# Two second-pass units per cycle while the attention ends, slots freed in fours, and two output buffers

## The edit

Cycles 128 to 136 take two units of the second pass each, so that 18 units run on three operand buffers and nine cycles fewer follow. The slots that the last block of scores leaves free are ordered so that slots 0 to 3 come free first, then 4 to 7, then 8 to 11. The first three loads, and all others, have another order of buffers, and the third is issued four cycles sooner. Output rows go by turns to `hn` and `oT`, each with a semaphore of its own for its stores.

```diff
@@ -39,8 +39,9 @@
     VU = 8
     TWO = VU * len(VISITS)
     LOADS2 = TWO // LU
-    CYCLES = ONE + TWO
-    TAIL = 9
+    TAIL_CYCLES = 9
+    TAIL = 2 * TAIL_CYCLES
+    CYCLES = ONE + TWO - TAIL_CYCLES
 
     ENDS = {}
     for v, (c, h, kind) in enumerate(VISITS):
@@ -79,7 +80,7 @@
         oT = sb("oT", [P, ROWS])
         xb_all = sb("xb", [P, 2, CT, D])
         hn = sb("hn", [P, CT, D])
-        outb = hn
+        outb = [hn[:, :, :], oT[:, :].rearrange("p (j d) -> p j d", j=CT)]
         xw_new = sb("xw_new", [P, 2, CT, D], f32r)
         bias_sb = sb("bias_sb", [P, D])
         ident = sb("ident", [P, P])
@@ -149,7 +150,7 @@
         h2_raw = sem("h2_raw"); h2T_ok = sem("h2T_ok"); xw_raw = sem("xw_raw"); xw_hi_ok = sem("xw_hi_ok")
         xw_lo_ok = sem("xw_lo_ok"); xw_kept = sem("xw_kept"); xw_back = [sem(f"xw_back{i}") for i in range(2)]
         loaded2 = [sem(f"loaded2_{i}") for i in range(5)]
-        z_hi_ok = sem("z_hi_ok"); z_ok = sem("z_ok"); out_ready = sem("out_ready"); stored = sem("stored")
+        z_hi_ok = sem("z_hi_ok"); z_ok = sem("z_ok"); out_ready = sem("out_ready"); stored = [sem(f"stored{i}") for i in range(2)]
 
         def wait(eng, s, value):
 
@@ -167,13 +168,23 @@
         spare = [8, 9, 10, 11]
         for b in range(1, 16):
             before = slot_of[-1]
-            freed = [before[j][0] for j in range(4)]
+
+            freed = [before[j][0] for j in (0, 3, 1, 2)]
             slot_of.append([[spare[0], spare[1]], [spare[2], spare[3]], [freed[0], freed[1]], [freed[2], freed[3]]])
             spare = [before[j][1] for j in range(4)]
 
         def unit_of(n):
 
             return n // 16, n // 8 % 2, n % 8
+
+        def second_units(n):
+
+
+            if n < ONE:
+                return [n - ONE]
+            if n < ONE + TAIL_CYCLES:
+                return [2 * (n - ONE), 2 * (n - ONE) + 1]
+            return [n - ONE + TAIL_CYCLES]
 
         def ring_of(y):
 
@@ -184,9 +195,9 @@
             return (y - TAIL) % 4, y - 4
 
 
-        buf_of, prior = [0, 1, 0], [None, None, 0]
-        for m in range(3, LOADS2):
-            buf_of.append((2, 3, 4, 1, 0)[(m - 3) % 5])
+        buf_of, prior = [], []
+        for m in range(LOADS2):
+            buf_of.append((0, 1, 2, 0, 1, 3, 4)[m] if m < 7 else (2, 0, 1, 3, 4)[(m - 7) % 5])
             same = [k for k in range(m) if buf_of[k] == buf_of[m]]
             prior.append(same[-1] if same else None)
         load_number = [sum(buf_of[k] == buf_of[m] for k in range(m + 1)) for m in range(LOADS2)]
@@ -251,10 +262,11 @@
                     sp.wait_ge(kept[i], 16 * ((last - i) // NT + 1))
                 if prior[m] is not None:
                     sp.wait_ge(lo_dve, LU * prior[m] + LU)
-                elif m < 2:
+                elif buf_of[m] < 2:
                     sp.wait_ge(adj_turned, ONE - LU + LU * m)
                 else:
-                    sp.wait_ge(p_turned, ONE)
+
+                    sp.wait_ge(p_turned, {2: ONE - GB, 3: ONE - GB // 2, 4: ONE}[buf_of[m]])
                 sp.dma_start(loaded[buf_of[m]], adjT[c, g, m % 2]).then_inc(loaded2[buf_of[m]], 16)
 
             def load_x1(i):
@@ -288,12 +300,11 @@
                     load2(0)
                 if n == 126:
                     load2(1)
+                if n == 128:
+                    load2(2)
                 if n == 130:
                     xw_half(1)
-                if n == 132:
-                    load2(2)
-                if n == 136:
-                    for m in (3, 4, 5, 6, 7):
+                    for m in range(3, 10):
                         load2(m)
                 if n >= 0 and n % 16 == 8 and n < ONE:
                     load_rows(n // 16)
@@ -301,7 +312,7 @@
                     keep_xw(n // 16 - 2)
                 if n >= 16 and n % 16 == 15:
                     keep_rows(n // 16 - 1)
-            for m in range(8, LOADS2):
+            for m in range(10, LOADS2):
                 load2(m)
                 if m == 24:
                     load_x1(0)
@@ -310,7 +321,8 @@
                     load_x1(2 + (m - 42) // 4)
             for i in (6, 7):
                 load_x1(i)
-            sp.wait_ge(stored, 16 * NQ * BLOCKS)
+            for i in range(2):
+                sp.wait_ge(stored[i], 16 * NQ * BLOCKS // 2)
 
         @block.gpsimd
         def _(pool):
@@ -557,8 +569,8 @@
                 else:
                     i = k - 8
                     dve.wait_ge(xb_in[i % 2], 16 * NQ * 4 + 16 * (i // 2 + 1))
-                    wait(dve, stored, 16 * NQ * i)
-                    nc.vector.tensor_tensor(outb[:, :, :], ps, xb_all[:, i % 2], ALU.add).then_inc(out_ready, 1)
+                    wait(dve, stored[i % 2], 16 * NQ * (i // 2))
+                    nc.vector.tensor_tensor(outb[i % 2], ps, xb_all[:, i % 2], ALU.add).then_inc(out_ready, 1)
 
             for n in range(-TURN_AHEAD, CYCLES + 4):
                 if 0 <= n < ONE:
@@ -616,11 +628,11 @@
                         query_low(c + 2)
                 if 0 <= n - TR_LAG < ONE:
                     prob_low(n - TR_LAG)
-                y = n - ONE
-                if 0 <= y + 1 < TWO:
-                    low2(y + 1)
-                if y - 2 in done_at:
-                    rows_done(done_at[y - 2][0])
+                for y in second_units(n):
+                    if 0 <= y + 1 < TWO:
+                        low2(y + 1)
+                    if y - 2 in done_at:
+                        rows_done(done_at[y - 2][0])
 
         @block.scalar
         def _(act):
@@ -769,7 +781,7 @@
                     act.wait_ge(out_ready, k - 7)
                     for q in range(NQ):
                         dst = out.rearrange("(h q j k s) d -> h q k s j d", h=2, q=NQ, j=CT, k=4)[c // 4, q, c % 4]
-                        act.dma_start(dst, outb[SQ * q:SQ * (q + 1)]).then_inc(stored, 16)
+                        act.dma_start(dst, outb[k % 2][SQ * q:SQ * (q + 1)]).then_inc(stored[k % 2], 16)
 
             for n in range(-1, CYCLES + 4):
                 if n >= 16 and n % 16 == 0 and n <= ONE:
@@ -812,15 +824,15 @@
                     x_std(1)
                 if 0 <= c < BLOCKS and at == 11:
                     std2(c)
-                y = n - ONE
-                if 0 <= y + 2 < TWO:
-                    high2(y + 2)
-                if y in done_at:
-                    take2(done_at[y][0])
-                if y - 1 in done_at:
-                    rows_high(done_at[y - 1][0])
-                if y - 3 in done_at:
-                    store(done_at[y - 3][0])
+                for y in second_units(n):
+                    if 0 <= y + 2 < TWO:
+                        high2(y + 2)
+                    if y in done_at:
+                        take2(done_at[y][0])
+                    if y - 1 in done_at:
+                        rows_high(done_at[y - 1][0])
+                    if y - 3 in done_at:
+                        store(done_at[y - 3][0])
 
         @block.tensor
         def _(pe):
@@ -1012,13 +1024,14 @@
                     pe.wait_ge(acc_out, c + 1)
                     wait(pe, xw_lo_ok, c)
                     turn_rows(0)
-                y = n - ONE
-                if y - 1 in done_at:
-                    rows2(done_at[y - 1][0])
                 if n < ONE:
                     unit(n)
-                elif y < TWO:
-                    unit2(y)
+                else:
+                    for y in second_units(n):
+                        if y - 1 in done_at:
+                            rows2(done_at[y - 1][0])
+                        if y < TWO:
+                            unit2(y)
                 if n == 2:
                     pe.wait_ge(late_in, 16 * LATE_LOADS)
                     pe.wait_ge(srow_ok, 4)
```

## The computation

```python
h = jnp.maximum(_layernorm(x, axis=-1), 0.0)
# layer 0
H_l = h @ W_l
H_r = h @ W_r
beta = jax.nn.softmax(H_l @ H_r.T, axis=-1)
O = (beta @ h) @ W_h @ W_g
x = x + adj @ h + gamma * O
# layer 1
h = jnp.maximum(_layernorm(x, axis=-1), 0.0)
xw = h @ weight
scale = jnp.sum(d_list * filt * d_list, axis=0)
x = x + adj @ (scale[:, None] * (adj @ xw)) + bias
```

## Where the time went without the edit

| what | value |
|---|---|
| median of 3 runs | 1132.6 us (1127.48 to 1132.68) |
| the profiled execution, its span | 1134.83 us, 1133.0 us |
| PE busy over the span | 1061.4 us (94%) |
| DVE, ACT busy | 849.1 us (75%), 716.1 us (63%) |
| stretch 740 to 760 us, PE busy | 16.03 of 20 us |
| stretch 780 to 840 us, PE busy, data moved | 60.00 of 60 us, 395 to 428 GB/s |
| stretch 1090 to 1100 us, PE busy, granted clock | 3.58 of 10 us, 0.58 |
| DMA from the store's issue to landing, after 1000 us | 1.6 / 5.2 / 19.6 us (least, median, most) |

### Its profile

How to read it: one execution, slowest core, us unless ns; L and a number is a source line. 1 busy time by engine, 2 the same in 40 slices (tenths; PEclk the granted TensorE clock), 3 DMA queues, 4 the chain that set the end, 5 groups by cost and what they waited for, 6 DMA issues and landing times.

```text
span 1133.0 us, 14523 instructions
## 1 busy us (share of the span) xinstructions
PE 1061.4 (94%) x5248; PEld 875.4 (77%) x5248; DVE 849.1 (75%) x1203; ACT 716.1 (63%) x905; POOL 323.9 (29%) x147
## 2 busy tenths in 40 slices
PE   3679999999999999999999999988999999999968
PEld 2468887887887887887887887766888888888756
DVE  4867878878878878778778778558886666688856
ACT  3666666566666666666666656547885555577745
POOL 1454444444444445444444444101000000000000
PEclk9989999999999999999999999999999999999989
DMA  9858877877877887886886797449998676699961
GB/s 206 233 163 217 211 198 202 207 211 197 214 211 194 218 221 183 216 225 182 209 229 186 200 236 263 166 162 427 430 384 313 251 286 245 229 367 405 377 252 38
DMA packets 120663, 270.93 MB, mean 239 GB/s; under 512 B 7952, under 2 KB 94736, under 8 KB 113168
## 3 DMA queue, kind: packets, MB, share of 16 engines
q1 hardware_dynamic: 113952, 267.41, 76.5%
q10 hardware_dynamic: 6640, 2.59, 1.0%
HBM read 195.00 MB, written 74.97 MB: 238 GB/s over the span
## 4 chain that ended last, share of the span: by engine, by line
PE 81%; DVE 10%; issue 3%; DMA 2%; ACT 2%; POOL 1%; ACTq 1%; SPq 0%; DVEq 0%; POOLq 0%
PE bank L874 13%; PE bank L885 9%; PE bank L898 5%; PE bank L980 5%; PE bank L982 5%; PE bank L981 5%; PE bank L900 5%; PE bank L899 5%; PE bank L985 5%; PE bank L987 4%; PE bank L913 4%; PE bank L986 4%; PE bank L915 4%; PE bank L914 4%; DVE probT L461 2%
## 5 line engine op out<-in xcount | busy, mean ns | idle before, releaser
L326 POOL TENSOR_TENSOR asplit<-turned,asplit 128x1024 fp32r<-128x1024 f32 x128 | 307.1, 2399 | 373.3 <-ACT asplit L679 373.3
L683 ACT ACTIVATE probT<-bank 128x1024 fp32r<-128x1024 f32 x128 | 131.5, 1027 | 252.7 <-PE bank L885 252.7
L437 DVE TENSOR_SCALAR_CACHE_REDUCE slots<-bank 128x1024 f32<-128x1024 f32 x128 | 156.5, 1222 | 85.8 <-PE bank L874 85.8
L461 DVE TENSOR_TENSOR probT<-bank,probT 128x1024 fp32r<-128x1024 f32 x128 | 156.3, 1221 | 78.6 <-ACT probT L683 77.2
L874 PE MATMUL bank<-keys,qsplit 128*128 128x512 f32 x768 | 202.3, 399 | 5.8 <-DVE keys L391 2.5
L874 PEld LDWEIGHTS bank<-keys,qsplit 128*128 128x128 f32 x768 | 143.3, 190 | 37.6 <-DVE slots L437 3.2
L457 DVE STREAM_TRANSPOSE turned<-adj_raw 128x1024 f32<-128x1024 f32 x128 | 158.9, 1242 | 0.3 <-issue 0.3
L692 ACT ACTIVATE slots<-slots,small 128x1024 f32<-128x1024 f32 x128 | 146.3, 1143 | 1.6 <-DVE small L444 1.5
L679 ACT ACTIVATE asplit<-turned 128x1024 fp32r<-128x1024 f32 x128 | 134.2, 1049 | 9.2 <-DVE turned L457 4.7
L885 PEld LDWEIGHTS bank<-ident,slots 128*128 128x128 f32 x1024 | 120.3, 141 | 17.1 <-issue 0.2
L885 PE MATMUL bank<-ident,slots 128*128 128x128 f32 x1024 | 133.4, 273 | 0.0
(11 more groups left out here) (153 smaller groups left out, 1784.1 us busy)
## 6 DMA issues: line engine op xcount, KB each, us to landing
slots<-adjT SPq DMA_DIRECT2D x33, 2048.0 KB, 10.1
adj_raw<-in_adj_dram SPq DMA_DIRECT2D x128, 512.0 KB, 8.4
adjT<-turned SPq DMA_DIRECT2D x128, 512.0 KB, 4.7
adj_raw<-adjT SPq DMA_DIRECT2D x23, 2048.0 KB, 9.9
xw_dram<-xw_new SPq DMA_DIRECT2D x14, 256.0 KB, 8.1
slots<-in_x_dram SPq DMA_DIRECT2D x8, 256.0 KB, 8.1
xb<-in_x_dram SPq DMA_DIRECT2D x32, 64.0 KB, 2.6
x_dram<-xb SPq DMA_DIRECT2D x8, 256.0 KB, 5.3
```

The source lines that it names most:

```text
L326: nc.gpsimd.tensor_tensor(a_lo[n % 2], turned[n % NT], a_hi[n % 2].bitcast(f32), ALU.subtract)\
L437: nc.vector.tensor_scalar(slot[slot_of[b][j][i]], sco_ps[:, :], -1.0, None, ALU.mult, ALU.min, accum_out=pmin[:, v:v + 1]).then_inc(sco_ou ...
L461: nc.vector.tensor_tensor(pT_lo, pT_ps[:, :], pT_hi.bitcast(f32), ALU.subtract).then_inc(pT_lo_ok, 1)
```

## Timing with the edit

Run time went up by 0.77%.

| kernel | runs | median us | least to most |
|---|---|---|---|
| before | 7 | 1127.48 | 1120.95 to 1133.90 |
| after | 7 | 1135.99 | 1134.93 to 1136.93 |

The changed kernel takes 1.0077 times the time of the kernel before, 95% interval 1.0039 to 1.0114: it is slower. The two profiled executions hide this. The one before took 1134.83 us (span 1133.0 us), near the slow end of its kernel; the one after took 1134.93 us (span 1133.1 us). Both traces have to be read for where the time lies, not for how much it is.

The account below looks back on a forecast made before the run. TensorE was taken to set the time, with only its idle time able to change. 1132.6 + 9.4 - 11.6 = 1130.4 us, stated as 1131.0 us because some removed wait might return; range 1125.0 to 1138.0 us.

Parts of the forecast that it names:

- Both mechanisms: Longer cycles at the attention's end, net +9.4 us, and the removed wait for the output store at the end, -11.6 us.
- the ring at the attention's end: Attention's last cycles, TensorE to ScalarE to VectorE and back: 4.91 us each, forecast 7.45 us with a second unit.
- The ring's cost, less what nine later cycles give back: Attention's end: eight cycles +20.3 us, the ninth +1.4 us, less 12.3 us for nine units leaving later; net about +9.4 us.
- Eight such cycles cost 20.3 us more: Attention's end: eight two-unit cycles at 7.45 us instead of 4.91 us, gaining VectorE's 1.15 us step and 1.39 us of matmuls.
- The store's wait: Kernel's end: VectorE waits 10.27 us for the output buffer's store, TensorE idles 9.08 us; removal put at -11.6 us.
- this wait should go, worth 9.1 + 2.5 = -11.6 us: Kernel's end: two output buffers remove 9.1 us of TensorE idle time and 2.5 us of lower clock.
- The way in which it was said it could come out slower: A store or row load still lands late behind 2 MB loads, half of 11.6 us stays: 1137 us; slower chance 0.18.
- the loads do not bind: Attention's end: the load queue was idle from 745 to 758 us, and the new order fetches in that time.
- two buffers are enough: Kernel's end: with two output buffers a store has about 22 us to land; the slowest needed 19.6 us.
- the 9 x 1.37 = 12.3 us that nine later units were to give back: Later second pass: nine units of six matmuls, 1.37 us each, leave that stretch and save 12.3 us.

## Afterwards

### Why the prediction was wrong

The forecast was no real change, 1131.0 us (1132.6 + 9.4 - 11.6, rounded up). The kernel became slower by 0.77%, 1127.48 to 1135.99 us. The direction was missed. Both mechanisms were there, but the loss was put too small and the gain too large, and both errors made the forecast too fast. That the time still lay in the range of 1125 to 1138 us is partly luck: the sum started 5.1 us too high.

- **The main cause of the slowdown** is the ring at the attention's end: turned probabilities, ScalarE's copy, VectorE's low half of them, the product, the next turn. With a second unit per cycle the changed kernel has VectorE make that unit's low half behind the low half of the probabilities, and TensorE needs it before the next product. The cycle grew from 4.9 to 7.4 us and more. What shows it: with everything of the change but the second unit per cycle the kernel took 1121.62 us, with the second unit 1135.99 us, and with the second unit and that one VectorE step moved ahead 1114.00 us.
- **The ring's cost, less what nine later cycles give back, was put at +9.4 us and is +14.4 us.** The step that failed is "Eight such cycles cost 20.3 us more". The usual cycle was sized well (7.45 us forecast, 7.40 to 7.49 us measured), but three of the seven whole cycles in the trace took 8.32, 8.99 and 9.03 us. One held eight small matmuls (0.89 us) that had fitted into the old cycle's idle time and now lengthened the ring. In the other two TensorE's clock went from 2.4 to 1.2 GHz soon after gaps of 2.1 us, matmuls starting 0.43 instead of 0.23 us apart. The seven cycles took 56.07 - 34.43 = 21.6 us more, where 7 x 2.54 = 17.8 us was counted. The whole stretch, up to the step behind the attention's last rows, took 67.00 instead of 41.01 us, 26.0 us more, where 20.3 + 1.4 = 21.7 us was counted.
- **The store's wait was put at -11.6 us and was worth about -4 to -6 us in the median.** The step that failed is "this wait should go, worth 9.1 + 2.5 = -11.6 us". It did go, but its size came from one profiled execution of 1134.83 us, and many executions do not have it. Of 23 executions of the kernel before, 11 took 1120.3 to 1123.0 us and the others 1126.1 to 1133.8 us. Profiled once more at 1120.17 us, that kernel had a store wait of 0.43 us and no idle TensorE from 1080 to 1110 us; at 1131.35 us it had 9.33 us of wait. Two output buffers alone gave 1121.89 us (1120.46 to 1123.89) beside a median of 1126.06 us. The sum also started from 1132.6 us, a median of three executions, none of them a short one; seven gave 1127.48 us. From the long executions the term was about right, as 1132.6 - 11.6 = 1121.0 us is near the 1121.89 us measured; so the 5.6 us by which the sum's 1130.4 us was too low are mostly the ring's 5.0 us. The direction was missed through the ring as well as through taking a wait of the long executions off the kernel as a whole.
- **The way in which it was said it could come out slower was not the one that happened.** It was that a store or a load of rows still lands late and half of the 11.6 us stays, 1137 us. The time came near that, but no output row of the changed kernel waits for a store.
- **That the loads do not bind held.** The new order of slots and loads, with two output buffers and one unit per cycle, gave 1121.62 us, as good as two output buffers alone (1121.89 us), and the stretch with two units ran at 5.0 to 5.9 us per cycle on the same loads once the order was right.
- **That two buffers are enough held.** In the changed kernel's trace no output row waits for a store, and TensorE is busy without a gap from 1000 to 1103 us.

From median to median, the second buffer takes 5.6 us off the 1127.48 us of before (to 1121.89 us), the loads 0.3 us, and the second unit per cycle adds 14.4 us, 1135.99 us. These steps are differences of medians and add up by themselves. The traces give the last one a second time: 26.0 us more in the stretch, less the 9 x 1.37 = 12.3 us that nine later units were to give back, is 13.7 us.

The order of the two VectorE steps matters because an engine that is idle for some us still does not pass a step that waits. The Trainium skill, in "PSUM — Partial Sum Buffer", section "Engine vs sequencer instructions", says that VectorE's queue is strictly first in, first out. The trace of the changed kernel agrees: VectorE was idle for 5.50 us up to 756.20 us, its next step waiting for ScalarE, while the low half of the second unit, whose input ScalarE had finished by 749.07 us, started only behind it, at 757.35 us. ScalarE's timeline has that input:

```profile
748.02 1.05 ACT L754 ACTIVATE qsplit<-slots 128x1024 fp32r<-128x1024 f32 x1
```

### What to carry to other kernels

When a step is doubled inside a ring of engines (each waits for the one before, and the first for the last), ask of each part of the second copy which wait it stands behind in its engine's list: here the place of one 1.2 us instruction was worth 22 us in nine cycles. A wait taken from one trace is worth in the median what it is in the median execution; where a kernel's times spread, as here by 1.2%, find out whether the profiled one is a long or a short one before taking a wait off a median. Idle time that a change adds inside a ring can cost more than its length, because the clock may fall with it: here the lower clock cost about 3 us beside 10.6 us of idle time.

### What was not expected of the hardware

TensorE's clock fell to its lower level with no gap longer than about 2.2 us. In the changed kernel's ring TensorE worked for about 5.3 us and idled for 2.1 us in a usual cycle, and the clock fell twice in the eight cycles. In the ring before (3.9 us of work and 1.0 us idle in a usual cycle) and in the one with VectorE's step moved ahead, where TensorE was almost never idle, it did not fall: the granted clock from 720 to 810 us is 1.00 in both, and 0.96 in the changed kernel. The Trainium skill, in "TensorE: Matmul & The Clock Gate", section "What's actually happening", says that the slow clock is the default and that activity releases it, with 2.4 and 1.2 GHz as the only levels. The traces agree on the levels, 0.23 and 0.43 us from matmul to matmul.

The same 64 KB stores, issued at the same place among the same 2 MB loads, took 20.0 us at the slowest in one execution and 13.7 us in another. Why the landing differs stays open. The Trainium skill, in "DMA: Bandwidth & Descriptors", section "Queues, rings and completion order", says that the write that counts a transfer as done lands only after every earlier write of that DMA engine, across its queues; no run here shows whether that is what the stores waited for.
